# A gated recurrence with a rotation beside it: the rotation's norms and the read sums in another order

## The diff under test

On VectorE, `rotation_norms` leaves step 22 for `between`, and `angles` goes to step 20. Block 0 takes read sums at steps 10 to 13, 18 to 21 and 26 to 29; the other blocks take ten of them at steps 22 to 31 and six in `between`. On ScalarE, `rotation_out` is split into squares, roots and outputs, and two `keep_states` move. All squares that TensorE sums are stored with the eight values of a vector outermost, so that neighbouring reads are of neighbouring positions.

```diff
-        qk_sq = region[:, 0:2 * HD * P].rearrange("p (s t i) -> p s t i", s=2, i=HD)
+        qk_sq = region[:, 0:2 * HD * P].rearrange("p (s i t) -> p s i t", s=2, i=HD)
...
-        reads_sq = late.take(HD * P).rearrange("p (t j) -> p t j", j=HD)
+        reads_sq = late.take(HD * P).rearrange("p (j t) -> p j t", j=HD)
...
-                    last = pe.matmul(bank(U + u)[:, 0:P], reads_sq[:, :, j], ident, start=False, stop=(j == HD - 1))
+                    last = pe.matmul(bank(U + u)[:, 0:P], reads_sq[:, j, :], ident, start=False, stop=(j == HD - 1))
...
-            def rotation_out(n, U):
-                u = 0
+            def rotation_squares(n):
 
                 act.wait_ge(vec_ready, n + 1)
                 act.activation(vec_sq, vec_cut, ACT.Square, scale=VEC_DOWN).then_inc(vec_squared, 1)
+
+            def rotation_roots(n, U):
+                u = 0
...
+
+            def rotation_out(n, U):
+                u = 2
                 act.wait_ge(rv_ready, n + 1)
...
                         stage(n + 1, ring_of_stage(n + 1))
-                        act.activation(qk_sq[:, 1], k_t, ACT.Square)
+                        keep_states(n, 2)
+                        act.activation(qk_sq[:, 1], k_t.rearrange("p t i -> p i t"), ACT.Square)
                         query_squares()
+                        rotation_squares(n)
                         lane_norms(n + 1, ring_of_stage(n + 1))
                     else:
                         for row in range(B + 1):
                             recurrence_side(n, row)
+                        rotation_squares(n)
+                        keep_states(n, 2)
+                    rotation_roots(n, ring_of_project(n))
+                    keep_states(n, 3)
                     rotation_out(n, ring_of_project(n))
-                    keep_states(n, 2)
                     if more:
                         sin_cos(n + 1)
                         spread(n + 1, 0)
                         spread(n + 1, 1)
-                    keep_states(n, 3)
                     memory_out(n, ring_of_project(n), more)
...
-            SUM_AT = (18, 19, 20, 21, 23, 24, 25, 26, 28, 29, 30, 31)
+            FIRST_SUM_AT = (10, 11, 12, 13, 18, 19, 20, 21, 26, 27, 28, 29)
+            LATER_SUM_AT = tuple(range(22, NC))
...
-            NORMS_AT = 22
+            ANGLES_AT = 20
...
-                    if c == NORMS_AT:
-
-                        rotation_norms(n)
-                        if more:
-                            angles(n + 1)
-
-                    if c in SUM_AT:
-                        sum_terms(n, SUM_AT.index(c))
-
-            def between(n, U, more=True):
-
-                fill = ((lane_sums, key_norms), (scale_keys,), (keys_to_start,), ())
-                for k, steps in zip(range(len(SUM_AT), READS), fill):
-                    if more:
-                        for step in steps:
-                            step(n + 1)
-                    sum_terms(n, k)
+                    if c == ANGLES_AT and more:
+                        angles(n + 1)
+
+                    if c in sum_at(n):
+                        sum_terms(n, sum_at(n).index(c))
+
+            def between(n, U, more=True):
+
+                fill = ((lane_sums, key_norms), (scale_keys,), (keys_to_start,), (keys_to_end,), (keep_halo,))
+                left = range(len(sum_at(n)), READS)
+                for i in range(max(len(fill), len(left))):
+                    if more and i < len(fill):
+                        for step in fill[i]:
+                            step(n + 1)
+                    if i == 0:
+                        rotation_norms(n)
+                    if i < len(left):
+                        sum_terms(n, left[i])
                 dve.wait_ge(terms_used, READS * (n + 1) + 4)
                 dve.sem_inc(reads_ready, 1)
                 if more:
-                    keys_to_end(n + 1)
-                    keep_halo(n + 1)
                     key_products(n + 1)
```

More of the change, by code:

```diff
@@ L629, in stage @@
                     for i in range(HD):
-                        pe.matmul(bank(U + u)[:, 0:P], ident, qk_sq[:, 1, :, i], start=(i == 0), stop=(i == HD - 1))
+                        pe.matmul(bank(U + u)[:, 0:P], ident, qk_sq[:, 1, i, :], start=(i == 0), stop=(i == HD - 1))
                 for i in range(HD):
-                    last = pe.matmul(bank(U + u)[:, P:2 * P], qk_sq[:, 0, :, i], ident,
+                    last = pe.matmul(bank(U + u)[:, P:2 * P], qk_sq[:, 0, i, :], ident,
                                      start=(i == 0), stop=(i == HD - 1))
@@ L904, in stage @@
                         if first:
-                            act.activation(qk_sq[:, 1], k_t, ACT.Square).then_inc(k_squared, 1)
+                            act.activation(qk_sq[:, 1], k_t.rearrange("p t i -> p i t"), ACT.Square).then_inc(k_squared, 1)
                         act.wait_ge(turned, U + u + 1)
@@ L968, in query_squares @@
             def query_squares():
-                act.activation(qk_sq[:, 0], q_t, ACT.Square, scale=float(np.sqrt(HD * RMS_EPS))).then_inc(qk_squared, 1)
+                act.activation(qk_sq[:, 0], q_t.rearrange("p t i -> p i t"), ACT.Square, scale=float(np.sqrt(HD * RMS_EPS))).then_inc(qk_squared, 1)
             def lane_norms(n, U):
@@ L1022, in memory_out @@
                 act.wait_ge(reads_ready, n + 1)
-                act.activation(reads_sq, reads, ACT.Square).then_inc(reads_squared, 1)
+                act.activation(reads_sq, reads.rearrange("p t j -> p j t"), ACT.Square).then_inc(reads_squared, 1)
                 act.wait_ge(turned, U + u + 1)
@@ L1449, in sum_terms, with sum_at @@
                                   AX.X, ALU.add).then_inc(terms_used, 1)
-            SUM_AT = (18, 19, 20, 21, 23, 24, 25, 26, 28, 29, 30, 31)
+            FIRST_SUM_AT = (10, 11, 12, 13, 18, 19, 20, 21, 26, 27, 28, 29)
+            LATER_SUM_AT = tuple(range(22, NC))
+            def sum_at(n):
+                return LATER_SUM_AT if n else FIRST_SUM_AT
             def rotation_norms(n):
@@ L1548, in attention @@
                 dve.wait_ge(k_squared, 1)
-                dve.tensor_reduce(read_norms[:, :], qk_sq[:, 1], AX.X, ALU.add).then_inc(k_summed, 1)
+                dve.tensor_reduce(read_norms[:, :], qk_sq[:, 1].rearrange("p i t -> p t i"), AX.X, ALU.add).then_inc(k_summed, 1)
                 lane_sums(0)
```

## What the kernel has to compute

```python
def step(carry, x):
    vec, St = carry
    ...
    rot = jnp.stack([x1 * ca - x2 * sa, x1 * sa + x2 * ca], axis=-1).reshape(b, D)
    vec_new = u * rot + r * c
    pred = jnp.einsum('bhij,bhi->bhj', St, kt)
    delta = vt - pred
    S_new = at[..., None, None] * St + bt[..., None, None] * (kt[..., :, None] * delta[..., None, :])
    read = jnp.einsum('bhij,bhi->bhj', S_new, qt)
    return ((vec_new, S_new), (vec_new, read))
...
m = _rmsnorm(reads, rms_m_w).reshape(b, s, D)
vread = _rmsnorm(vec_states, rms_v_w)
gate = jax.nn.sigmoid(og_in)
return (jnp.concatenate([m, vread], axis=-1) @ W_out + b_out) * gate
```

## Where the time went without the edit

| | |
|---|---|
| Median of 3 runs | 1222.78 us (1222.1 to 1225.92) |
| Profiled execution | 1226.91 us, span 1224.8 us |
| TensorE, VectorE busy | 839.9 us (69%), 850.0 us (69%) |
| ScalarE, GpSimd busy | 472.4 us (39%), 694.1 us (57%) |
| Mean granted TensorE clock | 0.797 of full speed |

### Its profile

One profiled execution on the slowest core, in us unless ns is written; L12 is line 12 of the kernel. 1 busy time (PEld: TensorE's weight loads), 2 busy tenths in 40 slices (PEclk: granted clock), 3 DMA queues, 4 the chain that ended last, 5 costly groups with the idle time before them and its releaser, 6 DMA issues.

```text
span 1224.8 us, 19200 instructions
## 1 busy us (share of the span) xinstructions
PE 839.9 (69%) x5196; PEld 696.5 (57%) x5197; DVE 850.0 (69%) x1784; ACT 472.4 (39%) x874; POOL 694.1 (57%) x939
## 2 busy tenths in 40 slices
PE   6279999993969870697428972502057379999990
PEld 6179999993435460444424451302036279999990
DVE  5765555565649979996599839997925865556553
ACT  3654444442474542245412443101113654444440
POOL 2036777661059845989269852998420047777750
PEclk9989999996968865697756965655655589999996
DMA  8101111113000000000000000000005101111115
GB/s 343 69 22 45 47 47 47 45 43 116 33 35 17 1 1 0 7 11 1 1 0 1 1 0 1 1 0 0 0 1 206 69 28 47 47 47 47 47 37 212
DMA packets 16213, 52.80 MB, mean 43 GB/s; under 512 B 5464, under 2 KB 5856, under 8 KB 15392
## 3 DMA queue, kind: packets, MB, share of 16 engines
q1 hardware_dynamic: 7072, 33.57, 7.0%
q0 software_dynamic: 9088, 18.63, 5.0%
HBM read 35.53 MB, written 16.65 MB: 43 GB/s over the span
## 4 chain that ended last, share of the span: by engine, by line
PE 57%; DVE 21%; ACT 8%; POOL 7%; issue 5%; DMA 2%; SPq 0%; DVEq 0%; ACTq 0%; POOLq 0%; PEldq 0%
PE gate_up_ps L538 21%; PE xt_eo_ps L548 10%; PE turn L598 7%; DVE arena L1448 3%; PE turn L478 2%; PE turn L600 2%; PE turn L577 2%; DVE arena L1484 2%; DVE gate_up_ps L1490 2%; PE turn L496 2%; ACT arena L918 1%; POOL arena L1666 1%; PE turn L621 1%; PE xt_eo_ps L525 1%; PE turn L619 1%
## 5 line engine op out<-in xcount | busy, mean ns | idle before, releaser
L538 PE MATMUL gate_up_ps<-arena 128*128 128x128 f32 x2272 | 281.1, 278 | 0.0
L538 PEld LDWEIGHTS gate_up_ps<-arena 128*128 128x128 f32 x2272 | 269.2, 195 | 0.0
L1616 POOL DMA_INDIRECT arena<-xn_dram,token_of x142 | 140.9, 992 | 192.2 <-DVE token_of L1221 147.9
L1625 POOL DMA_INDIRECT y_dram<-arena,dest_of x142 | 143.3, 1009 | 87.2 <-issue 54.5
L548 PE MATMUL xt_eo_ps<-arena 128*128 x1136 | 150.3, 276 | 1.3 <-DVE arena L1256 1.3
L804 ACT ACTIVATE arena<-gate_up_ps 128x512 f32<-128x512 f32 x142 | 84.8, 597 | 168.5 <-PE gate_up_ps L538 168.5
L1733 POOL TENSOR_TENSOR arena<-states,arena 128x512 f32<-128x512 f32 x64 | 81.0, 1266 | 119.1 <-ACT arena L1055 59.8
L548 PEld LDWEIGHTS xt_eo_ps<-arena 128*128 128x128 f32 x1136 | 138.3, 192 | 1.7 <-issue 1.7
L1247 DVE TENSOR_TENSOR arena<-arena,gate_up_ps 128x512 f32<-128x512 f32 x142 | 97.6, 687 | 56.0 <-ACT arena L804 33.6
L1263 DVE COPY arena<-arena 128x512 f32 x142 | 61.1, 431 | 77.6 <-issue 76.6
L810 ACT ACTIVATE arena<-arena 128x512 f32 x142 | 89.6, 631 | 58.4 <-PE gate_up_ps L538 57.0
(11 more groups left out here) (253 smaller groups left out, 1626.6 us busy)
## 6 DMA issues: line engine op xcount, KB each, us to landing
arena<-y_dram SPq DMA_DIRECT2D x16, 512.0 KB, 4.9
xn_dram<-arena SPq DMA_DIRECT2D x10, 512.0 KB, 2.6
arena<-gate_wt SPq DMA_DIRECT2D x2, 2048.0 KB, 10.6
arena<-up_wt SPq DMA_DIRECT2D x2, 2048.0 KB, 15.0
arena<-down_wt SPq DMA_DIRECT2D x2, 2048.0 KB, 19.4
arena<-xn_dram,token_of POOLq DMA_INDIRECT x142, 2.6
y_dram<-arena,dest_of POOLq DMA_INDIRECT x142, 2.3
X<-hidden SPq DMA_DIRECT2D x4, 512.0 KB, 6.1
```

Source lines behind the costliest of these rows:

```text
L538: last = pe.matmul(ps[:, k % 2, c * P:(c + 1) * P], weights[:, k % 2, c * P:(c + 1) * P], xsT[:, k % 2, :], start=True, stop=True)
L1616: pool.indirect_dma_start(out=rows[:, k, :], out_offset=None, in_=xn_dram, in_offset=bass.IndirectOffsetOnAxis(ap=token_of[:, j:j + 1], ax ...
L1625: pool.indirect_dma_start(out=y_dram, out_offset=bass.IndirectOffsetOnAxis(ap=dest_of[:, j:j + 1], axis=0), in_=eo[:, j % STORES, :], in_o ...
```

## On the chip

Run time went down by 2.9%.

The changed kernel takes 1187.53 us (median of four, 1186.59 to 1188.98) against 1222.99 us: ratio 0.9707, 95% interval 0.9688 to 0.9726. The two profiled executions are further apart than the medians, 1226.91 against 1186.59 us, so sums over their traces come to about 40 us.

The account below looks back on a forecast made before the run. VectorE was taken to bound the four attention blocks; GpSimd's rotation in block 3 starting some 14 us earlier, plus 9.4 us for fewer steps and sums, gave 23 us saved: 1199.5 us, range 1192 to 1211 us.

Parts of the forecast that it names:

- The wait for the roots: Blocks 0 to 2, VectorE after step 22: standing for ScalarE's rotation-norm roots, 37.8 us, all on the path, goes away.
- the 7.2 us for GpSimd's first terms: Block 3, step 18: VectorE stands 7.2 us until GpSimd has the first terms of the sums.
- 17.3 us a block: Blocks 1 and 2: wait, two sums and norms leave the recurrence, 17.3 us; 13 saved each after the tail.
- the sum at step 10: Block 0: VectorE stands some 14.3 us for GpSimd's terms; recurrence ends about 6 us later, block loses about 9.5.
- ScalarE's longer way to the read norms: Tails: ScalarE scales outputs, takes sine and cosine before squaring reads; some 4 us come back in blocks 1 and 2.
- Block 3: GpSimd starts its rotation some 14 us earlier; four steps and two sums fewer behind the first sum give 9.4 more.
- The layout of the squares: The new layout of the squares was put at well under 1 us.

## Afterwards

### Why the forecast named the right side and too small a gain

The main cause: the four blocks' time is VectorE's, and in blocks 1 and 2 its queue held two waits in a row, 7.2 us after step 18 for GpSimd's first read terms and then 15 us after step 22 for the roots of the rotation norms. The change moves both requests behind the moment at which they are met, and block 1 shrinks from 142.3 to 124.4 us, block 2 from 141.9 to 124.3. Neither move does it alone. With only the sums moved, the wait for the roots grew from 15.2 to 25.5 us and the kernel took 1222.65 us, against 1224.65 for the kernel before in the same series. With only the norms moved, the wait for the terms grew from 7.2 to 10.4 us, blocks 1 and 2 still took 136.2 and 137.6 us, and the kernel took 1215.21. In both of these block 0's sums kept their old steps; with both moves and block 0's sums so kept it took 1178.19, and as the change has it, with block 0's sums from step 10, 1187.53.

- The wait for the roots, 37.8 us in blocks 0 to 2, was said to go and to be all on the path: right. No such wait is left. In block 0, where no other long wait stood, moving the norms alone took 8.6 us out of the 32 steps (7.9 of them the wait) and gave 4.6 back in the tail.
- The step that failed: the forecast put the 7.2 us for GpSimd's first terms in block 3 alone. They stood in blocks 1 and 2 as well (7.17 and 7.18 us), so the recurrence (the 32 steps) was said to lose 17.3 us a block and lost 22.0 in block 1. VectorE's waits before showed it: 26.8 us in seven waits could not be one wait of 7.2. By the rows, 17.3 + 7.2 - 2.5 = 22.0; the last term is the next point.
- The angles at step 20 were counted at their old 2.5 us and took 5.0 in blocks 1 and 2, where GpSimd was at work. This step failed the other way, and it is worth little: with the angles after step 27, while GpSimd stood, they took 2.5 us again, but VectorE then stood 1.4 us for GpSimd's terms; each block took 1.0 us less, and the kernel 1188.83 us.
- In block 0 the sum at step 10 asks for terms that GpSimd has only 13.3 us later (14.3 forecast). The block takes 8.1 us more, 9.5 forecast. With this block's sums from step 18 the kernel took 1178.19 us and the block 12.2 us less. Right in kind and near in size.
- ScalarE's longer way to the read norms was said to give back some 4 us in the tail (`between`) of each block: right, 40.5 us against 36.5 in block 1, with a wait of 2.6 us ahead of the read norms.
- Block 3 was said to end earlier with GpSimd, and then by the four steps and two sums that no longer lie behind its first terms: right. The first sum comes 25.3 us earlier (825.54 against 850.85), not 14, since blocks 1 and 2 gave more and block 0 lost less. From there to the end it is 15.3 us shorter, where 9.4 were forecast; 4.3 of these lie in the traces' last tail and go with the granted clock (0.60 before, 0.86 after), which no run ties to the change.
- The layout of the squares was said to be worth well under 1 us: right as far as these runs can show. With it put back the kernel took 1188.97 us. TensorE's weight loads get shorter, and ScalarE's squares 1.0 us longer each.

Worked by blocks, the forecast had +9.5 - 13 - 13 - 7 = -23.5 us (block 3's share being 23.3 less the 16.5 with which it starts earlier). With the two overlooked waits (-14.4), the slower angles (+5) and the shorter stall of block 0 (-1.4) it comes to -34.3 us, against -35.5 measured.

### What to carry to other kernels

List every wait of the bounding engine with its place, once per block, and check that the places add up to the total of the view; a wait seen in one block stands in its sisters until the rows say otherwise. Two waits in a row on one queue cover each other: taking away the first only lengthened the second (from 15.2 to 25.5 us), so they are priced together, by the time at which the later one is met. And asking later cures a wait, but each block must be asked by its own producer's time: GpSimd's first terms were there 38.1 us after the start of block 0 (426.14 - 388.04) and 52.6 us after that of block 3 (825.54 - 772.92). Block 0 may ask sooner than the others, but step 10 was 13.3 us too soon; from step 18 the kernel took 9.3 us less. A step between these two was not tried.

### What the runs showed that was not expected

The angles' instructions, which read and write SBUF (the on-chip memory) alone, can stretch on VectorE while GpSimd works. In block 1 of the changed kernel the first of them kept its 0.69 us and the next three took 1.64, 1.21 and 1.47, where 0.69, 0.43 and 0.69 are their times beside an idle GpSimd. The sums, which also have SBUF alone, kept their 0.75 us. In the kernel with the sums at their old steps one angle instruction took 3.95 us, which takes 0.69 us beside an idle GpSimd. GpSimd's timeline at that time:

```profile
707.64 1.09 POOL L1748 TENSOR_TENSOR arena<-arena 128x64 f32<-128x64 f32 x4
708.70 1.26 POOL L1745 TENSOR_TENSOR arena<-states,arena 128x512 f32<-128x512 f32 x1
709.93 0.30 POOL L1748 TENSOR_TENSOR arena<-arena 128x64 f32<-128x64 f32 x1
710.19 1.25 POOL L1745 TENSOR_TENSOR arena<-states,arena 128x512 f32<-128x512 f32 x1
711.41 0.56 POOL L1748 TENSOR_TENSOR arena<-arena 128x64 f32<-128x64 f32 x2
```

VectorE's instruction began at 708.57, when GpSimd was already at work, and ended at 712.52, half a microsecond after this string, which is nearly its 0.69 us. By these times it did not get in between two of GpSimd's instructions. The Trainium skill, page "SBUF — State Buffer", section "SBUF: two separate sides", calls the port pair that the two engines share "an **exclusive lock**, not a bandwidth split"; the trace agrees in that the engine that came second stood, with 3.95 against 0.69 us.

A square that reads every eighth fp32 value (32 bytes apart) costs ScalarE 2.05 us for 1024 values a partition, against 1.04 with neighbours. On TensorE a weight load of values 32 bytes apart took 336 ns with the full clock granted (1.00 from 584.4 to 588.2 us in the kernel before, 2.4 GHz); of neighbouring values its median was 192 (the changed kernel's granted clock was 0.96 from 594.0 to 596.1 us, where 16 of them lie). The Trainium skill, page "SBUF — State Buffer", section "Door 1: The DMA port swizzle", gives SBUF lines of 16 bytes, with a penalty where each access goes to a new line; a step of 32 bytes does so, and both durations agree. Here the layout only chose which engine pays.
